# High and low part of the second expert weight side by side, taken by one 512 column matmul

## The diff under test

The two parts of W2 move into one tile, for each chunk of 128 hidden values the 256 high columns and then the 256 low ones. The high part of the relu output takes all 512 columns in one matmul, into the whole PSUM bank; the low part takes the 256 high columns, added to the lower half of the bank. The high x low product thus stands in the upper half, and VectorE adds it in a second pass, behind a semaphore (e_half) that orders the two passes.

```diff
-            w2 = [[sb(f"w2{p}{k}", [P, HC, D], F32R) for k in "hl"] for p in range(2)]
+            w2 = [sb(f"w2{p}", [P, HC, 2, D], F32R) for p in range(2)]
...
+            e_half = sem("e_half")
...
-                    nc.scalar.copy(w2[p][0][:, 2 * q:2 * q + 2, :], w2r[p][:, 2 * q:2 * q + 2, :]).then_inc(w2_hi, 1)
+                    nc.scalar.copy(w2[p][:, 2 * q:2 * q + 2, 0, :], w2r[p][:, 2 * q:2 * q + 2, :]).then_inc(w2_hi, 1)
...
-                                last = mm3(pe, ps_e[p][s][:, 0:D], [m[:, h, s * P:(s + 1) * P] for m in midT],
-                                           [w[:, h, :] for w in w2[p]], h == 0, h == HC - 1)
+                                mh, ml = (m[:, h, s * P:(s + 1) * P] for m in midT)
+                                pe.matmul(ps_e[p][s][:], mh, w2[p][:, h].rearrange("q k d -> q (k d)"),
+                                          start=(h == 0), stop=False)
+                                last = pe.matmul(ps_e[p][s][:, 0:D], ml, w2[p][:, h, 0, :], start=False,
+                                                 stop=(h == HC - 1))
...
-                    dve.tensor_tensor(w2[p][1][:, at, :], w2r[p][:, at, :], f32(w2[p][0][:, at, :]),
+                    dve.tensor_tensor(w2[p][:, at, 1, :], w2r[p][:, at, :], f32(w2[p][:, at, 0, :]),
                                       ALU.subtract).then_inc(w2_lo, 1)
...
                     for s in range(2):
                         r = dve.tensor_tensor(esb[p][:, s, :], ps_e[p][s][:, 0:D], b2s[p][:], ALU.add)
+                    r.then_inc(e_half, 1)
+                    dve.wait_ge(e_half, t + 1)
+                    for s in range(2):
+                        r = dve.tensor_tensor(esb[p][:, s, :], ps_e[p][s][:, D:2 * D], esb[p][:, s, :], ALU.add)
                     r.then_inc(e_out, 1)
```

## What the kernel has to compute

```python
x = x + attn(layernorm(x))                       # scores, causal mask, softmax, V
h = layernorm(x) @ W_in + b_in
probs = softmax(h @ W_gate + b_gate)
topv, topi = top_k(probs, 2); topv /= topv.sum()
mid  = relu(einsum('nd,edh->neh', h, W1) + b1)   # 256 -> 1024, for each expert
eout = einsum('neh,ehd->ned', mid, W2) + b2      # 1024 -> 256
x = x + einsum('ne,ned->nd', route, eout) @ W_out + b_out
```

## Where the time went without the edit

| what | before |
|---|---|
| median of the timed runs | 1116.85 us |
| profiled execution: time, span | 1114.45 us, 1112.4 us |
| PE busy, matmuls | 1060.0 us (95%), 8071 |
| PE weight load busy | 1014.4 us (91%) |
| VectorE busy | 859.4 us (77%) |
| ScalarE busy | 550.0 us (49%) |
| GpSimd busy | 212.4 us (19%) |
| granted TensorE clock, mean | 0.983 |

### Its profile

How to read it: one execution, slowest core, us unless ns; L and a number is a source line. 1 busy time by engine, 2 the same in 40 slices (tenths; PEclk the granted TensorE clock), 3 DMA queues, 4 the chain that set the end, 5 groups by cost and what they waited for, 6 DMA issues and landing times. The chain is left out here.

```text
span 1112.4 us, 23294 instructions
## 1 busy us (share of the span) xinstructions
PE 1060.0 (95%) x8071; PEld 1014.4 (91%) x8071; DVE 859.4 (77%) x2229; ACT 550.0 (49%) x1218; POOL 212.4 (19%) x265
## 2 busy tenths in 40 slices
PE   7999999999999999999649999999999999999868
PEld 6889999899999999998549999999999999999858
DVE  6878777777776776666638888888888888888568
ACT  3434444433434343444316656656656666666334
POOL 1001111110111111011211212222222212222270
PEclk9999999999999999999969999999999999999979
DMA  3212111110111101001667666676676666676566
GB/s 101 78 44 63 62 54 58 44 53 24 54 48 39 39 29 44 20 30 40 154 154 233 221 239 225 224 247 218 216 252 220 219 245 220 211 251 221 168 227 228
DMA packets 117346, 153.39 MB, mean 138 GB/s; under 512 B 14940, under 2 KB 99102, under 8 KB 117280
## 3 DMA queue, kind: packets, MB, share of 16 engines
q1 hardware_dynamic: 110464, 135.71, 37.9%
q0 software_dynamic: 6816, 16.83, 4.2%
HBM read 123.85 MB, written 30.49 MB: 139 GB/s over the span
## 5 line engine op out<-in xcount | busy, mean ns | idle before, releaser
L1088 ACT ACTIVATE mid<-ps_h,b1s 128x256 f32<-128x256 f32 x312 | 132.5, 481 | 167.7 <-PE ps_h L41 163.3
L1054 POOL DMA_INDIRECT expert_rows<-esb,eidx x78 | 78.4, 1005 | 364.4 <-DVE esb L1203 343.4
L533 ACT ACTIVATE scores<-scores,negm 128x512 f32<-128x512 f32 (+2 forms) x144 | 98.8, 687 | 79.9 <-DVE negm L814 79.9
L808 DVE CUSTOM_DVE_ANT_0 scores<-ps_s,causal 128x512 f32<-128x512 f32 (+2 forms) x144 | 93.0, 646 | 38.1 <-PE ps_s L41 25.5
L1189 DVE CAST midTh<-mid 128x512 fp32r<-128x512 f32 x156 | 72.6, 466 | 54.4 <-ACT mid L1088 54.4
L1191 DVE TENSOR_TENSOR midTl<-mid,midTh 128x512 fp32r<-128x512 f32 x156 | 109.6, 703 | 5.3
L486 POOL DMA_INDIRECT routed_rows<-trow,slot x64 | 62.8, 982 | 238.2 <-DVE slot L892 211.9
L39 PE MATMUL ps_e<-w20h,midTh 128*128 128x256 f32 x320 | 92.0, 288 | 0.0
L39 PE MATMUL ps_h<-xrTh,w10h 128*128 128x256 f32 x320 | 90.6, 283 | 1.4 <-DVE xrTl L1182 1.4
L41 PE MATMUL ps_e<-w20h,midTl 128*128 128x256 f32 x320 | 90.6, 283 | 0.0
L40 PE MATMUL ps_e<-w20l,midTh 128*128 128x256 f32 x320 | 90.5, 283 | 0.0
(11 more groups left out here) (240 smaller groups left out, 3564.0 us busy)
## 6 DMA issues: line engine op xcount, KB each, us to landing
scores<-in_L_ffn_W_dram SPq DMA_DIRECT2D x40, 1024.0 KB, 7.5
w1r<-in_L_ffn_W_dram SPq DMA_DIRECT2D x19, 1024.0 KB, 5.1
w2r<-in_L_ffn_W_dram SPq DMA_DIRECT2D x19, 1024.0 KB
xr<-routed_rows SPq DMA_DIRECT2D x39, 257.0 KB, 2.7
yt<-expert_rows SPq DMA_DIRECT2D x16, 512.0 KB, 5.8
b2s<-in_L_ffn_b_dram SPq DMA_DIRECT2D x39, 128.0 KB, 3.0
xn<-in_L_attn_x_dram SPq DMA_DIRECT2D x16, 256.0 KB, 2.8
xres<-in_L_attn_x_dram SPq DMA_DIRECT2D x32, 128.0 KB, 2.6
```

The costliest lines, as they stand in the source:

```text
L533: nc.scalar.activation(p, p, ACT.Exp, bias=negm[:, i:i + 1], scale=SCALE, accum_out=lsum[:, i, c:c + 1]).then_inc(exp_done, 1)
L808: dve.tensor_tensor_reduce(scores[:, g % NS, 0:w], ps_s[g % 2][:, 0:w], mask, 1.0, NEG, ALU.add, ALU.max, mxs[:, i, c:c + 1]).then_inc(sco ...
L1054: pool.indirect_dma_start(yk, bass.IndirectOffsetOnAxis(ap=eidx[p][:, s:s + 1], axis=0), esb[p][:, s, :], None, bounds_check=K2 * S - 1, o ...
L1088: r = nc.scalar.activation(mid[:, h, :], ps_h[q % 2][:, k * TS:(k + 1) * TS], ACT.Relu, bias=b1s[p][:, h:h + 1])
```

## Expected

The prediction took TensorE to bound the expert stage: 1116.85 us less 4.7 for merged matmuls plus 0.9 for the exposed last pair gives 1113.05. It named 1112.9 us, range 1109.0 to 1115.6.

## On the chip

Run time stayed within half a per cent, down by 0.35%.

The changed kernel takes 1112.69 us (median of 8 runs, 1111.6 to 1114.68), the one before 1116.57 us beside it (8 runs, 1116.28 to 1117.39): ratio 0.9965, 95% interval 0.9955 to 0.9976, so 3.9 us faster. The time that was forecast was 1112.9 us.

A forecast was written before the change was run, and what follows sets the result against it.

The forecast's parts named there:

- TensorE is the bound in this stage: Expert stage, 700 to 800 us: TensorE busy all 100 us, VectorE 87.20, so time saved on TensorE comes off the end.
- A 512 column matmul saves 0.0075 us against two of 256, 4.7 us in all: Second layer matmuls into ps_e: 0.2325 us instead of 0.240, 16 times per tile, 39 tiles.
- VectorE's second pair takes about 0.85 us and fits into 1.45 us of idle time, leaving 0.5: Each tile's end: two more VectorE adds, wait included, fit before the next tile's first relu; present two take 0.75 us.
- After the last tile the pair is exposed, 0.9 us: After the last tile nothing follows to hide VectorE's new pair of adds, so 0.9 us is given back.
- The sum: Whole kernel: 1116.85 - 4.7 + 0.9 = 1113.05 us, named as 1112.9 in case the saved weight load is worth more.
- The rival, VectorE pushed past the tile's length: Second pair takes 1.9 us, VectorE sets the pace: 0.4 us more per tile, 1132 us; slower by over 0.2%: chance 0.09.

## Review

### Why the prediction was right, and which terms were off

Main cause: one 512 column matmul is a little cheaper than two of 256. In the expert stage TensorE sets the pace, busy for 100 of 100 us before and after. Its second layer went from 5.84 to 5.73 us per tile, 0.11 us in each of 39 tiles, 4.3 us. With the 512 column matmul alone cut back into two of 256 columns, and layout, half banks and both VectorE passes kept as changed, the second layer took 5.84 us again and the kernel 1.0013 times the one before (1.0004 to 1.0022), while the full change has 0.9965 (0.9955 to 0.9976).

- *TensorE is the bound in this stage.* Right: its 0.11 us per tile is found again in the step from tile to tile, 11.94 us before and 11.83 after.
- *A 512 column matmul saves 0.0075 us against two of 256, 4.7 us in all.* The mechanism held, the size was a little high: a pair of 512 and 256 took 0.3527 us (0.3525 was implied), three of 256 took 0.360 by start times of two digits, and the whole second layer shows 0.11 / 16 = 0.0069 us a time, 4.3 us. The step that 512 column matmuls have in the attention stage, 0.2325 us, thus carried over to the expert stage.
- *VectorE's second pair takes about 0.85 us and fits into 1.45 us of idle time, leaving 0.5.* Right in kind, slightly dear: it took 0.79 us and left 0.69. With the second pass left out, the second layer stayed at 5.73 us and VectorE waited 1.35 us instead: nothing of the pass is on the path inside the tiles.
- *After the last tile the pair is exposed, 0.9 us.* The first store behind the last bias add came after 2.38 us instead of 1.60: 0.78 us. The time without the second pass agrees (ratio 0.9957 against 0.9965, some 0.9 us), though that difference is inside the intervals.
- *The sum.* 4.3 - 0.8 = 3.5 us by the trace, 3.9 us measured with an interval of 2.7 to 5.0. The sum of the forecast was 4.7 - 0.9 = 3.8 us, and the time named, 1112.9 us, a little below it. Two terms that were each some tenths too large cancelled in part. That the time came within 0.2 us of the forecast is luck as well, since the measured gain is known only to about 1 us.
- *The rival, VectorE pushed past the tile's length.* It did not come, but it was nearer than it looks in a single tile. With the second pass done twice VectorE had no idle time left in front of the next relu output; an ordinary tile still took 11.83 us, but the kernel lost 3.6 us against the changed one, in a few tiles where ScalarE waited for a weight load (5.4 us) and TensorE then waited for ScalarE (4.4 us).
- *Not in the prediction: what starts behind VectorE's result.* GpSimd's stores wait for the second pass, and a later tile's load of weights is issued behind them. From the issue of a load to its first use the kernel before left 8.4 us, the changed one 7.4, the one with the pass done twice 6.3, while a load lands after 5.1 us in the median. The changed kernel lost nothing by it: its trace lists no wait for such a load in the loop.

What the saved 0.0069 us consists of is only partly settled. Halving the weight load of two of the three matmuls of the kernel before shortened its second layer from 5.84 us to 5.63 in one tile and 5.68 in the next, at the same number of matmuls and columns, so a good part of it can be the load that the merged matmul spares. But those matmuls also wrote half the rows of PSUM, and matmul and load always come in pairs here; they were not taken apart further.

The Trainium skill's page "TensorEngine Tiling (Array Packing)", section "Instruction Overhead", puts about 60 cycles of overhead on each matmul; at 2.4 GHz that would be an estimate of 0.025 us for each matmul saved and 15.6 us for the kernel. Here it was 0.0069 us and 4.3 us, and the measurement decides: in this stream without a gap, a matmul less brought about a quarter of that estimate.

The Trainium skill's page "Perfetto Trace Analysis", section "Identifying the Most-Contended Engine", holds matmul busy time to be a poor measure of how close TensorE is to its limit and offers two others instead, the arithmetic done as a share of the peak and the busy share of the weight loads. The first half agrees with this trace, where matmul busy time was 100 us of 100 on both sides of a real gain. The last needs care here: the share of the loads fell from 100.00 to 93.61 while the step of a tile fell by 0.9% (0.11 of 11.94 us), since loads shown as 0.19 us long started 0.12 us apart and so covered all the time before.

### What to carry to other kernels

Where TensorE streams without a gap, price a merge of matmuls by the distance of start times of the wide and the narrow form in the kernel's own trace: here 0.2325 against 2 x 0.120 us, a gain of 3%. The shown duration of the matmul saved (0.28 us) is not the gain. Then see what the merge hands to the engine that empties PSUM: here it was free as long as that engine had idle time in every tile, and the last tile paid it in full (0.78 us). Look also at what is issued behind that engine's result: here each pass took about 1 us from the time that the next load of weights has to land, and the kernel with the pass done twice lost 3.6 us in a few tiles although its ordinary tile stayed the same.

### What had not been expected of the hardware

Halving the width of two of three weight loads brought more (0.16 to 0.21 us per tile) than taking one of three matmuls with its load away at unchanged columns (0.11 us): the step of a 256 column matmul, 0.120 us, is not a matter of its columns alone. It depends on the width of the weights loaded beside it or on the rows of PSUM that it writes; which of the two is open. And a further pass of VectorE, priced at 0.79 us, went into 0.69 us of idle time without lengthening an ordinary tile, since instructions that follow each other at once overlap by 0.08 us of their shown durations.
